# Five warming matmuls in place of three, and an early first activation, in a three-layer compressed-interaction kernel

### Which function is being tuned?

```python
B, F0, D = (512, 39, 16)          # r_inputs is (512, 39, 16), all float32
x0 = inputs
xk = inputs
for idx, (W, b) in enumerate([(w0, b0), (w1, b1), (w2, b2)]):   # W: (39, fk, 128), fk = 39, 64, 64
    z = jnp.einsum('bhd,bkd,hks->bsd', x0, xk, W) + b[None, :, None]
    z = jax.nn.relu(z)
    if idx != n_layers - 1:
        half = z.shape[1] // 2
        xk = z[:, :half, :]
        direct.append(z[:, half:, :])
    else:
        direct.append(z)
logit = jnp.sum(jnp.concatenate(direct, axis=1), axis=-1)
```

### Which lines change?

TensorE multiplies the zeros five times instead of three. ScalarE, once it has issued its two loads, waits for the zeros and applies a relu to one column of them. It writes this to a column of `direct` that chunk 1 overwrites later. Before, its first activation was the relu that reads layer 0 of chunk 0 (`maps`), and a load of the activation table stood in front of that.

```diff
-WARM = 3
+WARM = 5
...
             act.dma_start(w0_staged[:, 0:W0_CUTS[1], :, :], w0[:, 0:W0_CUTS[1], :, :]).then_inc(w0_loaded[0], 16)
             act.dma_start(bias[:, :], b).then_inc(bias_loaded, 16)
+            act.wait_ge(warm_ready, 1)
+            nc.scalar.activation(direct[:, 1, 0:1], final[:, 0:1], ACT.Relu)
             act.wait_ge(bias_loaded, 16)
             spread_maps1(0)
```

### What does the profiler show before the change?

The page is one execution under the profiler, slowest core; times in us unless marked ns, Lnnn a source line. Parts: engine busy times, 40 slices in busy tenths (PEclk is TensorE's granted clock), DMA queues, the critical chain, the costliest instruction groups (busy, mean ns, idle before and its releaser), DMA issues.

```text
span 558.3 us, 6212 instructions
## 1 busy us (share of the span) xinstructions
PE 550.0 (99%) x2012; PEld 378.3 (68%) x2012; DVE 528.2 (95%) x490; ACT 381.6 (68%) x429; POOL 518.9 (93%) x236
## 2 busy tenths in 40 slices
PE   7999999999999999999999999999999999999997
PEld 3346667777777767777777777767677777777765
DVE  4679999999999999999999999999999999999976
ACT  0447685877768687685777777677776867767654
POOL 0349999999999999999999999999999999999995
PEclk8999999999999999999999999999999999999999
DMA  8997382754838276491836738175492836736000
GB/s 329 416 411 320 124 336 74 287 235 172 355 89 328 110 279 258 150 373 63 340 130 214 313 148 340 58 281 238 156 371 73 301 154 234 303 127 225 26 2 9
DMA packets 21633, 122.18 MB, mean 219 GB/s; under 512 B 2528, under 2 KB 3552, under 8 KB 11360
## 3 DMA queue, kind: packets, MB, share of 16 engines
q1 hardware_dynamic: 21312, 121.51, 57.1%
q10 hardware_dynamic: 288, 0.26, 0.2%
HBM read 121.24 MB, written 0.52 MB: 218 GB/s over the span
## 4 chain that ended last, share of the span: by engine, by line
PE 91%; POOL 3%; issue 2%; DVE 1%; ACT 1%; DMA 1%; ACTq 0%
PE z L632 91%; POOL lo L536 3%; DMA raw<-w 1%; DVE exact L445 1%; ACT maps L696 0%; POOL w_lo L552 0%; ACT L696 0%; DVE raw L445 0%; ACT hi L677 0%; ACT final L717 0%; DVE sums L474 0%; DVE w_exact L497 0%; ACTq L295 0%
## 5 line engine op out<-in xcount | busy, mean ns | idle before, releaser
L536 POOL TENSOR_TENSOR lo<-raw,hi 128x1024 fp32r<-128x1024 f32 x206 | 487.7, 2398 | 9.4 <-ACT hi L677 7.7
L677 ACT ACTIVATE hi<-raw 128x1024 fp32r<-128x1024 f32 (+1 forms) x221 | 225.6, 1030 | 121.6 <-DVE raw L445 112.2
L445 DVE TENSOR_TENSOR raw<-spread,maps 128x1024 f32<-128x1024 f32 x192 | 228.3, 1209 | 3.0 <-POOL lo L536 1.5
L632 PE MATMUL z<-hi,w_hi 128*128 128x512 f32 (+1 forms) x563 | 227.7, 409 | 0.0
L632 PE MATMUL z<-hi,w_lo 128*128 128x512 f32 x517 | 203.9, 394 | 0.0
L632 PE MATMUL z<-lo,w_hi 128*128 128x512 f32 x548 | 192.0, 440 | 0.2 <-POOL lo L536 0.2
L632 PE MATMUL z<-exact,w_exact 128*128 128x512 f32 (+1 forms) x378 | 178.0, 598 | 3.2 <-DVE exact L445 2.4
L632 PEld LDWEIGHTS z<-lo,w_hi 128*128 128x128 f32 x548 | 102.5, 188 | 50.6 <-issue 28.7
L632 PEld LDWEIGHTS z<-hi,w_hi 128*128 128x128 f32 (+1 forms) x563 | 105.7, 188 | 32.4 <-issue 7.2
L632 PEld LDWEIGHTS z<-exact,w_exact 128*128 128x128 f32 (+1 forms) x378 | 71.4, 190 | 65.9 <-issue 53.4
L632 PEld LDWEIGHTS z<-hi,w_lo 128*128 128x128 f32 x517 | 97.0, 188 | 23.8 <-issue 0.7
(11 more groups left out here) (21 smaller groups left out, 74.1 us busy)
## 6 DMA issues: line engine op xcount, KB each, us to landing
spread<-x_spread SPq DMA_DIRECT2D x80, 1024.0 KB, 8.2
fields<-x_fields SPq DMA_DIRECT2D x31, 768.0 KB, 6.8
fields<-x_fields SPq DMA_DIRECT2D x15, 512.0 KB, 5.5
w_exact<-w SPq DMA_DIRECT2D x10, 256.0 KB, 14.5
spread<-x_fields SPq DMA_DIRECT2D x1, 768.0 KB, 10.1
raw<-w SPq DMA_DIRECT2D x1, 640.0 KB, 6.7
spread<-x_fields SPq DMA_DIRECT2D x1, 512.0 KB, 10.8
out<-sums SPq DMA_DIRECT2D x8, 64.0 KB, 7.6
```

Source lines behind the costliest of these rows:

```text
L445: nc.vector.tensor_tensor(products, by_field, by[0:rows, :].unsqueeze(1).to_broadcast([rows, tiles, COLS]), ALU.mult).then_inc(ready, 1)
L536: nc.gpsimd.tensor_tensor(low_part(layer, c, k), raw[low_rows(layer, k), PLACE[S][layer, c, k] % RAW_RING, 0:tiles_in(layer, k), :], hi[lo ...
L632: mm = nc.tensor.matmul(z_of(layer, c)[:, :], w[0:rows, :], part[0:rows, :], start=(step == FIRST_STEP[layer, c] and p == 0), stop=(step = ...
L677: nc.scalar.activation(hi[0:rows, count % HI_RING, 0:tiles, :], products, ACT.Copy).then_inc(hi_ready, 1)
```

### How long did it take before?

| what | value |
|---|---|
| time, median of 3 runs | 559.42 us (559.24 to 559.48) |
| span of the profiled execution | 558.3 us |
| PE busy | 550.0 us, 99% of the span |
| DVE, POOL, ACT busy | 528.2 us (95%), 518.9 us (93%), 381.6 us (68%) |
| PEclk, first of 40 slices | 8 (tenths of full speed), 9 in all others |
| granted TensorE clock, mean | 0.996 |
| chain that ended last | PE 91%, POOL 3%, issue 2% |

### What happened to the run time?

About level: a run takes 0.15% less time than it did.

| | before | after |
|---|---|---|
| median of 21 runs | 559.42 us | 558.76 us |
| lowest to highest | 559.24 to 560.23 us | 558.56 to 558.89 us |
| ratio | | 0.9985, interval 0.9979 to 0.9991 |
| span of the profiled execution | 558.3 us | 557.0 us |

The change saves 0.66 us of the median, 0.12%. The ratio of 0.9985 is close to that of the means (558.76 over 559.52 us), which also count the 4 of the 21 executions of before that took 560.01 to 560.23 us. The two profiled spans differ by 1.3 us, twice as much, and the highest time of before lies 0.8 us above its median while all of after lie within 0.33 us. These two facts are what the experiments had to explain.

What follows compares the result with a forecast made beforehand. The prediction took TensorE, busy for 99% of the span, to bound the kernel. Warming gains 0.9 us and the table load's removal 0.4, together 1.3 us, giving 558.1 us, between 557.7 and 559.3.

Steps and rivals of the forecast that it cites:

- TensorE bounds the kernel, and what is saved at the start reaches the end: Whole kernel: TensorE is busy 99% of the span, so a microsecond saved at the start should reach the end.
- The first real matmuls run at the low clock, and the warming gains 0.9 us there: Start of layer 0: records take 0.86 us against 0.44 at full clock; two more warming matmuls gain 0.9 us on TensorE.
- Two more matmuls of zeros end near 7.6 us, delay nothing and leave a gap of 0.3 us: Before the first real matmul at 7.93 us: four added records take 1.7 us at full clock and delay nothing.
- Taking out the table load gives 0.38 us, TensorE's wait: Between layers 0 and 1: of the load's 1.28 us only TensorE's wait before the record at 20.11 comes back.
- The load of the spreads (the other factor of layer 1's products) may hold back some tenths: Layer 1 of chunk 0: its spreads arrive a little ahead of use and may hold back some tenths.
- The clock may fall in the new gap near 11.4 us: Gap of 0.7 us before the second couple: low clock for some 3.4 us costs 1.7 us, giving 559.8 us.
- The forecast of 1.3 us: Total gain claimed: 0.9 us on TensorE from warming plus 0.4 us from the table load.
- The likeliest outcome named: Kernel time: faster by over 0.2%, given a chance of 0.58.

### Why was the prediction right about the sign and twice too high about the size?

The main cause of the measured 0.66 us is the table load, not the warming. With the early activation alone the kernel took 558.86 us, with the five matmuls of zeros alone 559.42 us, with both 558.88 us, and without either 559.48 us, all on one chip.

The executions of the kernel before are of two kinds. In most, here called usual, TensorE's clock stays up once it has risen; in the others, the profile of before among them, it falls to half at about 8 us, for some 3.4 us (an estimate from the granted clock of 0.57 from 8 to 12 us).

- **TensorE bounds the kernel, and what is saved at the start reaches the end: right.** TensorE loads the third weights of layer 1 of the first chunk of columns (chunk 0) 0.68 us earlier (at 19.98 us in a usual execution of the kernel before, at 19.30 us after), and the time fell by 0.66 us.
- **The first real matmuls run at the low clock, and the warming gains 0.9 us there: this is the step that failed.** It took one profiled execution for all. The kernel before was then timed 67 more times, with the span and the mean clock of each execution. In 48 of the 67 the mean clock was 0.999 or 1.0 and the time 559.3 to 559.6 us; in the other 19 it was 0.996 or 0.997 and the time 560.0 to 560.4 us. The profile of before has a mean clock of 0.996 and a span of 558.3 us. With the 1.8 us by which time exceeds span in each of these runs, that execution took about 560.1 us, an estimate: it was one of the minority. In a usual one the first couple already ran at full clock with three matmuls of zeros (four records in 1.98 us, as after the change), and two more had nothing to give.
- **Where the clock does fall, the warming gives back 0.66 us, not 0.9.** The weights of the last tile of layer 0 (12 rows) were loaded at 14.97 us in the profile of before, at 14.31 us in a usual execution, and at 14.28 us after. The forecast left out that a couple that had to wait starts slower (0.53 us to its third weight load in place of 0.43) and that the third couple's products were begun 0.08 us later in the profile of after (11.09 against 11.01 us). In whole executions of before a low clock costs about 0.77 us (560.24 against 559.47, the medians of the 19 and of the 48). That was seen in 19 of 67 executions of before, in 3 of 11 of the early activation alone, and in none of the 32 timed of the changed kernel. So the two extra matmuls cut the upper tail of the times: the highest fell from 560.43 to 558.92 us. On the mean they do count: it is 559.02 us with the early activation alone and 558.83 with both. One of the 12 executions with the five matmuls alone still took 563.94 us, at a mean clock of 0.997, and that one is unexplained.
- **Two more matmuls of zeros end near 7.6 us, delay nothing and leave a gap of 0.3 us: wrong, and it cost nothing.** They ended at 7.94 us in one profile of the changed kernel, with no gap, and in another they held the first real matmul back to 8.63 us. The forecast had the two added ones at full clock, but the spacing of the weight loads reached 0.43 us only near 5.6 us in the first and near 7.3 us in the second. The delay of 0.7 us stayed hidden, as the second couple waited for VectorE's products in both (its weights were loaded at 10.48 and at 10.38 us).
- **Taking out the table load gives 0.38 us, TensorE's wait: right in kind, too small.** It gave 0.62 us with three matmuls of zeros (559.48 to 558.86) and 0.54 with five (559.42 to 558.88). The wait was read from TensorE's matmul row, whose ends are modelled. The spacing of the weight loads is the better measure: between layer 0 and layer 1 of chunk 0 TensorE has eight records of the next chunk (`early`), and from their first weights to the third weights of layer 1 it took 4.62 us before and 3.97 us after, 0.65 us less. The rest of the 1.28 us lay in the shadow of these eight records, as forecast.
- **The load of the spreads (the other factor of layer 1's products) may hold back some tenths: wrong.** VectorE did wait for that load, some 0.6 us after its other input was ready. But with it moved ahead in the queue, the product started at 16.93 us in place of 17.48, the same stretch of weight loads took 3.97 us, and the time was 558.86 us.
- **The clock may fall in the new gap near 11.4 us: it did not.** The second couple began after a gap of 0.58 us in TensorE's row, and the granted clock was 1.00 from 8 to 12 us and after.

The rows of the profile of before on which the second and third points rest, full speed at 4.89 us and the 12 rows at 14.97:

```profile
4.89 0.19 PEld L641 LDWEIGHTS z<-final 128*128 128x128 f32 x1 [0.38 <-issue]
...
14.97 0.29 PEld L632 LDWEIGHTS z<-exact,w_exact 12*128 12x128 f32 x2 [0.76 <-DVE exact L445]
```

The forecast of 1.3 us was the sum for an execution of the minority, and there it was exact by accident: 0.66 for the clock and 0.65 for the table load, in place of 0.9 and 0.4, and the two profiled spans do differ by 1.3 us. For the median only the second term counts. The time of 558.76 us lies in the forecast range of 557.7 to 559.3 and near neither of its ends. The likeliest outcome named was faster by over 0.2%; the measured gain (0.12% of the median, 0.15% by the ratio) belongs to the second, within 0.2%, given 0.38. The numbers of before could not settle it: the time was 559.42 us and the span 558.3, but that the two lie 1.8 us apart was only measured later, and the three times of before (559.24 to 559.48) had no member of the other kind among them.

Why the clock differs from one execution to the next is not settled by an experiment. What the traces show is when full speed first came, by the spacing of the weight loads: near 4.9 us in the profile of before and near 5.0 us in that of the early activation alone, both with the clock at half from about 8 to 11.5 us; after 5.9 us in the usual execution of before, with no fall. TensorE was given the same work up to then. With five matmuls of zeros it came near 5.6 us in the profile of after and near 7.3 us in that of the warming alone and in a second one of the changed kernel, with no fall in any. In each of the first two TensorE had stopped at about 6 us and was idle until about 8; in the usual execution of before it stopped at 6.94 and was idle for 1.0 us. These are single profiles, and no run varied the gap alone. The Trainium skill, in "TensorE: Matmul & The Clock Gate", Part 1, says that the span of time over which the gate judges activity is "free-running" and does not restart with the kernel, so that the moment of the rise varies from run to run. The traces agree that it varies: TensorE's first matmul stands at 1.45 us in all of them, the rise lies between 4.9 and 7.3 us, and it differs by 1.7 us between two executions of the changed kernel (5.6 and 7.3). That page of the Trainium skill puts the variation at 0.5 us to either side; it is wider here, and the measurement decides. That the period does not restart is not shown by any run here.

### What carries over to other kernels?

Before a term is built on a low clock seen at one place of one profile, compare that execution with the others: its span, its mean clock and the spread of the times. Work that only warms TensorE can leave the median alone and remove the upper tail, and it takes a row of times to see this. Where a table load stands in ScalarE's first critical wait, take it out if another engine is really starved by it, and count the gap on TensorE by the spacing of its weight loads, not the load's own 1.28 us and not the idle time printed before a matmul.

### What did the runs show of the hardware?

- **The granted clock does not show the low level that a kernel begins with.** With one matmul of zeros it read 1.00 from 8 to 12 us, though weight loads followed each other in 0.86 us (0.34 + 0.52), against 0.43 at full speed. The same holds for the first microseconds of the other profiles here: 1.00 from 0 to 4 us in the profiles of before and after, with weight loads 0.86 us apart. A fall after a rise does show (0.57 over the same stretch in the profile of before).
- **The first use of the table cost its load and no more.** The load takes 1.28 us in the profile, at 15.52 us in the usual execution of before, and the relu after it starts at 16.81. The Trainium skill, "ScalarE: Activation LUTs", section "What ACT_TABLE_LOAD costs", gives about 1283 ns for the load, which the trace agrees with, and a drain of 1380 ns beside it for a switch to another set, which no run here shows, as each kernel loads a table once.
- **The kernel with too little warming varies more.** With one matmul of zeros the times spread over 1.3 us (559.51 to 560.80). With five they spread over 0.25 us on the same chip, in the kernel whose first spreads are loaded earlier (558.76 to 559.01), and over 0.22 us on another (558.70 to 558.92).
